# The output projection one tile later, and expert lists counted by matmul instead of by running additions

## What was changed

TensorE computes the output projection three steps behind the scores, no longer two, and ahead of the other late work of the step; it uses one PSUM bank (6) for it and bank 7 for the gate logits, where it had two banks by turns and a part of bank 5. The reading of a tile's attention output (LAG_O) stays two steps behind. ScalarE and VectorE take some operations of the next pair's normalization in other steps. VectorE finds the best eight (top8) in step 5 and marks them in step 0 of the next round, where it did so in steps 6 and 7. GpSimd's additions are gone: the counts of each tile are made after the stage by matmul against a column of ones, and the counts of the tiles ahead by one more matmul against a constant matrix (earlier_h); ScalarE subtracts from the capacity as it reads. The selection takes all 128 rows with zeros in the other expert's half, where it took 64.

```diff
 LAG_PROBS = 1
-LAG_OUT = 2
+LAG_O = 2
+LAG_OUT = 3
 LAG_RES = 3
...
+                    q, t = tile_at(p, m, LAG_OUT)
+                    if live(q):
+                        wait(pe, "oT_done", TILES, q, t + 1)
+                        wait(pe, "res_done", TILES, q, t)
+
+                        nc.tensor.matmul(bank[6][:, :], oT[:, t % 2, :], w_out_hi[:, :], start=True, stop=False)
+                        nc.tensor.matmul(bank[6][:, :], oT[:, t % 2, :], w_out_lo[:, :],
+                                         start=False, stop=True).then_inc(S("out_ps"), 1)
+
+                    if live(q):
+                        wait(pe, "logits_done", TILES, q, t)
+                        nc.tensor.matmul(bank[7][:, 0:E], oT[:, t % 2, :], w_out_gate_hi[:, :],
+                                         start=True, stop=False)
+                        nc.tensor.matmul(bank[7][:, 0:E], oT[:, t % 2, :], w_out_gate_lo[:, :],
+                                         start=False, stop=True).then_inc(S("logits_ps"), 1)
...
-                    q, t = tile_at(p, m, LAG_OUT)
-                    if live(q):
-                        wait(pe, "oT_done", TILES, q, t + 1)
-                        wait(pe, "res_done", TILES, q, t - 1)
-
-                        nc.tensor.matmul(bank[6 + t % 2][:, :], oT[:, t % 2, :], w_out_hi[:, :], start=True, stop=False)
-                        nc.tensor.matmul(bank[6 + t % 2][:, :], oT[:, t % 2, :], w_out_lo[:, :],
-                                         start=False, stop=True).then_inc(S("out_ps"), 1)
...
+            def sums_of(first, end, at):
+                for n in range(first, end):
+                    last = nc.tensor.matmul(bank[at][:, n:n + 1],
+                                            chosen_all[:, 2 * n:2 * n + 2, :].rearrange("p e t -> p (e t)"), one_h[:, :],
+                                            start=True, stop=True)
+                last.then_inc(S("list_sums_ps"), 1)
+
+            def earlier_of(first, end, at):
+                nc.tensor.matmul(bank[at][:, first:end], earlier_h[:, :], tile_sum[:, first:end],
+                                 start=True, stop=True).then_inc(S("list_sums_ps"), 1)
 
             def rows_of(n, at):
                 two = bass.ds(n * 2, 2)
-                rows = bank[at][:, 0:LROW]
-                nc.tensor.matmul(rows, chosen_all[:, two, :].rearrange("p e t -> p (e t)"), upto_h[:, :],
-                                 start=True, stop=False)
-                nc.tensor.matmul(rows, before_all[:, two, :].rearrange("p e t -> p (e t)"), ones_h[:, :],
-                                 start=False, stop=True).then_inc(S("list_rows_ps"), 1)
+                nc.tensor.matmul(bank[at][:, 0:LROW], chosen_all[:, two, :].rearrange("p e t -> p (e t)"), upto_h[:, :],
+                                 start=True, stop=True).then_inc(S("list_rows_ps"), 1)
...
             pe.wait_ge(S("chosen_done"), PAIRS)
-            pe.wait_ge(S("before_done"), ALL_TILES - 1)
+            sums_of(0, 3, 0)
             for n in range(3):
                 rows_of(n, (2, 6, 4)[n])
+            sums_of(3, E // 2, 1)
+            pe.wait_ge(S("list_summed"), 1)
+            earlier_of(0, 3, 0)
             for n in range(3):
-                select(n, n, ((2, 3), (6, 7), (4, 5))[n])
+                select(n, n, (3, 7, 5)[n])
+            pe.wait_ge(S("list_summed"), 3)
+            earlier_of(3, E // 2, 1)
+            pe.wait_ge(S("list_summed"), 4)
             tokens_in(0, 0)
...
+            def choose(q):
+                if isinstance(q, int) and q == 0:
+                    dve.wait_ge(S("dummy_stored"), 16 * 3 * (DUMMY // P))
+                wait_apart(dve, ("top8_done", 1, q, 1))
+                for s in range(TILES):
+                    last = nc.vector.match_replace(l_left[:, s, :], top8[:, s, :], l_cen[:, s, :], TAKEN)
+                last.then_inc(S("l_left_done"), 1)
+                wait(dve, "l_left_done", 1, q, 1)
+                nc.vector.tensor_scalar(chosen_all[:, :, bass.ds(q * TILES, TILES)],
+                                        l_left[:, :, :].rearrange("p t e -> p e t"), 0.5 * TAKEN, None,
+                                        ALU.is_lt).then_inc(S("chosen_done"), 1)
...
+                            if isinstance(p, int) and p == PAIRS:
+                                choose(PAIRS - 1)
...
+                    if m == 0 and live(p - 2):
+                        choose(p - 2)
...
-                    if m == 7 and live(p - 1):
-                        wait(pool, "chosen_done", 1, p - 1, 1)
-                        for s in range(TILES):
-                            if isinstance(p, int) and p == PAIRS and s == TILES - 1:
-                                continue
-                            wait(pool, "before_done", TILES, p - 1, s)
-                            nc.gpsimd.tensor_tensor(before_all[:, :, bass.ds((p - 1) * TILES + (s + 1), 1)],
-                                                    before_all[:, :, bass.ds((p - 1) * TILES + s, 1)],
-                                                    chosen_all[:, :, bass.ds((p - 1) * TILES + s, 1)], ALU.add
-                                                    ).then_inc(S("before_done"), 1)
-
             rounds(pool, body)
```

More of the change, by code:

```diff
@@ L113, in attention_router_moe @@
         upto_h = sb("upto_h", [P, LROW], BF16)
-        ones_h = sb("ones_h", [P, LROW], BF16)
+        one_h = sb("one_h", [P, 1], BF16)
         ramp_h = sb("ramp_h", [P, CAP], BF16)
@@ L121, in attention_router_moe @@
         chosen_all = sb("chosen_all", [P, E, ALL_TILES], BF16)
-        before_all = sb("before_all", [P, E, ALL_TILES], BF16)
-        list_rows = sb("list_rows", [P, 3, LROW + 1], BF16)
+        tile_sum = sb("tile_sum", [P, E // 2], BF16)
+        left_at = sb("left_at", [P, E // 2])
+        earlier_h = sb("earlier_h", [P, P], BF16)
+        list_rows = sb("list_rows", [P, 3, 2, LROW + 1], BF16)
         list_ends = sb("list_ends", [P, 3, 2])
@@ L217, in attention_router_moe @@
         l_left = sb1("l_left", [P, TILES, E])
-        ramp_f = sb1("ramp_f", [P, HALVES, P])
+        ramp_f = sb1("ramp_f", [P, HALVES + 1, P])
         zeros = l_left[:, :, :].rearrange("p t e -> p (t e)")
@@ L370, in _ @@
                 load_x(0, m)
-            sp.dma_start(ramp_f[:, :, :], const[5:7, :, :].rearrange("c p n -> p c n")).then_inc(S("route_loaded"), 16)
+            sp.dma_start(ramp_f[:, :, :], const[5:8, :, :].rearrange("c p n -> p c n")).then_inc(S("route_loaded"), 16)
             sp.wait_ge(S("zeros_ready"), 1)
@@ L507, in _ @@
             pe.wait_ge(S("const_loaded"), 16 * CONST_LOADS)
-            pe.wait_ge(S("const_done"), 5)
+            pe.wait_ge(S("const_done"), 7)
             def body(p):
@@ L532, in body @@
                     if live(q1):
[L533 to L540, removed]
                         if m == 5:
@@ new lines, in body @@
+                    if live(q):
[4 more added lines that the diff above has]
+                                         start=False, stop=True).then_inc(S("logits_ps"), 1)
+                    q, t = tile_at(p, m, LAG_PROBS)
@@ new lines, in body @@
+                    if live(q):
+                        if t == 0:
+                            wait(pe, "v_done", 1, q, 1)
+                        wait(pe, "probsT_done", TILES, q, t + 1)
+                        wait(pe, "o_read", TILES, q, t)
+                        for i in range(t // 2 + 1):
+                            last = nc.tensor.matmul(bank[5][:, P * (t % 2):P * (t % 2 + 1)],
+                                                    v_sb[:, t % 2, i, :, :].rearrange("p w c -> p (w c)"),
+                                                    probsT[:, t % 2, P * i:P * (i + 1)],
+                                                    start=(i == 0), stop=(i == t // 2))
+                        last.then_inc(S("o_ps"), 1)
@@ new lines, in body @@
+                    if live(q1):
+                        if m == 4:
+                            wait(pe, "c_norm_done", 1, q1, 1)
+                            wait(pe, "x_gate_read", 2, q1, 2)
+                            for i in range(JT):
+                                last = nc.tensor.transpose(bank[0][:, P * i:P * (i + 1)],
+                                                           c_norm[:, 2 * i:2 * i + 2, :].rearrange("p t c -> p (t c)"),
+                                                           ident[:, :])
+                            last.then_inc(S("chT_ps"), 1)
@@ L587, in body @@
[L587 to L591, removed]
-                                         start=True, stop=False)
-                        nc.tensor.matmul(bank[5][:, 2 * P:2 * P + E], oT[:, t % 2, :], w_out_gate_lo[:, :],
-                                         start=False, stop=True).then_inc(S("logits_ps"), 1)
@@ L595, in body @@
[L595 to L606, removed]
@@ L622, in select @@
                 for r in range(2):
```

(126 more changed lines are left out.)

6 lines of the change are left out of this document (2 added, 4 removed).

## The program it belongs to

```python
# x: 16 sequences x 512 tokens x 512; attention in a latent of 64, then a layernorm
c = x @ W_to_kv.T @ W_compress.T
ch = layernorm(c) * ln_gamma + ln_beta
q, k, v = rope(ch @ W_q.T), rope(ch @ W_k.T), ch @ W_v.T
o = softmax(causal(q @ k.T / 8)) @ v
z = o @ W_comp2lat.T
x = layernorm(x + z @ W_to_kv + z @ W_out_res.T + b_out_res)
# mixture of experts: 8192 tokens, 64 experts, the best 8 each, at most 256 tokens for an expert
probs = softmax(x @ gate_w.T)
top_w, top_i = top_k(probs, 8)
pos = rank of the token among the tokens of the same expert      # by a running count
xg[e] = tokens of expert e with pos < 256                        # 256 x 512
y[e] = (silu(xg[e] @ w_gate[e]) * (xg[e] @ w_up[e])) @ w_down[e]
x = layernorm(x + sum over the chosen experts of top_w * y)
```

## Where the time went without the edit

| | |
|---|---|
| median of 3 runs | 1163.94 us (1161.82 to 1164.68) |
| the profiled execution's own time | 1163.65 us |
| its span | 1161.9 us |
| TensorE matmul busy | 910.1 us (78%) |
| VectorE busy | 834.4 us (72%) |
| ScalarE busy | 680.4 us (59%) |
| GpSimd busy | 686.5 us (59%) |
| mean granted clock of TensorE | 0.902 |

### Its profile

One profiled execution on the slowest core, in us unless ns is written; L12 is line 12 of the kernel. 1 busy time (PEld: TensorE's weight loads), 2 busy tenths in 40 slices (PEclk: granted clock), 3 DMA queues, 4 the chain that ended last, 5 costly groups with the idle time before them and its releaser, 6 DMA issues.

```text
span 1161.9 us, 23466 instructions
## 1 busy us (share of the span) xinstructions
PE 910.1 (78%) x6186; PEld 808.2 (70%) x6186; DVE 834.4 (72%) x2036; ACT 680.4 (59%) x1282; POOL 686.5 (59%) x936
## 2 busy tenths in 40 slices
PE   4888788688764399999999999999999999910000
PEld 4666676576653299999999999999999999910000
DVE  3367777677685688787878787878787877527775
ACT  0267767666776266666666666666666666514343
POOL 0145756655667436666666666666666666436554
PEclk9899998898898599999999999999999999965555
DMA  8358668758596389999999999999999999689999
GB/s 296 109 200 304 238 229 309 259 196 312 194 324 244 108 264 280 272 282 273 284 275 281 274 280 275 278 274 285 275 280 275 279 271 289 128 215 405 407 407 351
DMA packets 123960, 313.17 MB, mean 270 GB/s; under 512 B 21776, under 2 KB 22928, under 8 KB 114704
## 3 DMA queue, kind: packets, MB, share of 16 engines
q1 hardware_dynamic: 95248, 241.40, 59.7%
q0 software_dynamic: 28672, 71.32, 25.9%
HBM read 208.28 MB, written 104.40 MB: 269 GB/s over the span
## 4 chain that ended last, share of the span: by engine, by line
PE 63%; POOL 10%; DVE 10%; issue 5%; DMA 5%; ACT 3%; SPq 2%; POOLq 0%; DVEq 0%; ACTq 0%
PE bank L665 32%; PE bank L681 15%; PE bank L641 5%; PE bank L573 2%; POOL before_all L1263 2%; PE bank L602 2%; PE bank L527 2%; DMA out<-x_sb 2%; ACT x_sb L1176 2%; DMA w_gu<-running_sum_odd 2%; DVE oT L785 2%; POOL f_shift L1326 2%; POOL c_rstd L1217 1%; POOL f_rstd L1323 1%; DVE l_left L855 1%
## 5 line engine op out<-in xcount | busy, mean ns | idle before, releaser
L665 PE MATMUL bank<-xgT_lo,gu_hi 128*128 128x256 f32 x1024 | 296.4, 289 | 0.0
L665 PE MATMUL bank<-xgT_hi,gu_lo 128*128 128x256 f32 x1024 | 290.7, 284 | 0.0
L665 PE MATMUL bank<-xgT_hi,gu_hi 128*128 128x256 f32 x1024 | 290.6, 284 | 0.0
L665 PEld LDWEIGHTS bank<-xgT_lo,gu_hi 128*128 128x128 f32 x1024 | 197.0, 192 | 5.4
L665 PEld LDWEIGHTS bank<-xgT_hi,gu_lo 128*128 128x128 f32 x1024 | 197.5, 193 | 2.4
L665 PEld LDWEIGHTS bank<-xgT_hi,gu_hi 128*128 128x128 f32 x1024 | 197.1, 192 | 0.0
L1275 POOL DMA_INDIRECT xg<-token_table,rows_get x128 | 140.7, 1099 | 70.9 <-issue 42.7
L1107 ACT CAST xgT_hi<-bank 128x512 fp32r<-128x512 f32 x128 | 69.0, 589 | 187.8 <-PE bank L641 187.8
L926 DVE TENSOR_TENSOR gu_lo<-w_gu,gu_hi 128x2048 fp32r<-128x2048 f32 x64 | 146.8, 2293 | 37.2 <-ACT gu_hi L1113 30.7
L1285 POOL DMA_INDIRECT running_sum_odd<-x_sb,rows_put x64 | 122.5, 1915 | 41.6 <-issue 31.6
L1113 ACT CAST gu_hi<-w_gu 128x2048 fp32r<-128x2048 f32 x64 | 122.7, 1917 | 0.0
(11 more groups left out here) (163 smaller groups left out, 2142.9 us busy)
## 6 DMA issues: line engine op xcount, KB each, us to landing
w_gu<-w_experts SPq DMA_DIRECT2D x64, 1024.0 KB, 6.1
w_dn<-w_experts SPq DMA_DIRECT2D x64, 512.0 KB, 6.9
xT_sb<-xT SPq DMA_DIRECT2D x8, 2048.0 KB, 10.3
x_sb<-x SPq DMA_DIRECT2D x64, 256.0 KB, 3.7
running_sum_odd<-zero_rows SPq DMA_DIRECT2D x16, 1024.0 KB, 5.3
token_table<-x_sb SPq DMA_DIRECT2D x64, 256.0 KB, 2.1
running_sum<-x_sb SPq DMA_DIRECT2D x64, 256.0 KB, 2.6
x_sb<-running_sum SPq DMA_DIRECT2D x32, 512.0 KB, 7.8
```

The lines of the kernel that those rows point to most:

```text
L665: last = nc.tensor.matmul(bank[2 + 4 * r + u][:, CAP * f:CAP * (f + 1)], w[:, r, at:at + P], t[:, r, k, :], start=(k == 0 and i == 0), sto ...
```

## Timing with the edit

Change in run time: -3.0%.

The kernel with the change took 1129.18 us (median of 4 runs, 1125.09 to 1130.16), the kernel before 1163.13 us on the same chip. The ratio is 0.9701, with a 95% interval of 0.9673 to 0.9729: 34 us faster. The profiled executions have spans of 1161.9 and 1126.8 us, 35.1 us apart.

The account below looks back on a forecast made before the run. The prediction took a chain crossing engines, not one full engine, to bound the attention stage. Terms 30 (six full rounds) + 4 (drained round) + 1 (first live) + 0 (end) + 1.7 (experts), about 37 us, gave 1127 us, range 1110 to 1148.

Parts of the forecast that it names:

- Five us a round: Attention stage: additions (5.5 us, about 6 with handover) go; all parts together credited 5 us a round, 30 over six full rounds.
- The choice, 1 us: End of the attention stage: the last choice no longer waits for exponentials and sums, 1 us.
- The projection, 1 us in the first live round and an unpriced relief elsewhere: Attention stage: projection's slack gives the first live round about 1 us; TensorE no longer waits for the same step's subtraction.
- TensorE as the next bound: Attention rounds: TensorE's 34.30 us busy become the next bound, so only 5 us a round are credited.
- The end of the stage, nothing won: Attention stage's end: 4 us of additions and 1 of choice go; products cost 3.5, two copies and a product 1.5.
- The expert stage, 1.7 us: Expert stage: one product goes in each of 29 pairs, half of 0.12 us at twice the clock, 1.7 us.
- The way to end slower: Attention stage: one projection bank makes TensorE and VectorE wait, 0.8 us at 64 tiles, 51 us: about 1178; slower 0.04.

## Afterwards

### Why the prediction was right, and where its steps were not

The forecast was 1127 us, in a range of 1110 to 1148; 1129.18 us were measured. Direction and size hold, but the way to them misses in one large step.

**The main cause.** Most of the 34 us comes from two parts that are worth more together than apart: GpSimd no longer adds up the counts, and VectorE no longer marks the best eight at the end of a round. With the counts by matmul alone the kernel took 1149.05 us (14.5 us under the kernel before in the same comparison), with the move of the choice alone 1159.52 (4.7 under), with both 1132.29 (31.2 under). Some 5 us of the counts' share lie behind the last choice, where the lists are made and used (779.4 us before, 774.3 with the counts by matmul alone). The projection three tiles behind, with the moved normalization steps, adds the last 3.1, close to the noise.

**Five us a round.** The prediction read 5.5 us of additions in the chain of a 42 us round, 6 with the handover, and took 5 us a round for all parts together. They brought 17.1 us in four middle rounds, 4.3 each, so the term was close. But the additions' removal alone brought 2.7 (41.8 to 39.1), in the fastest of its runs: the marks and the writing of the choice, 1.57 and 0.60 us just ahead of the first addition on the chain, stayed, and now stood in the way of the next round's row maximum and of the projection's input. This is the step that failed: the chain was read as if what lay ahead of the removed link were harmless.

**The choice, 1 us.** It was credited by itself only for the last pair, and there that is about right: with only the last choice put back late the kernel took 3.3 us more, of which its trace places 1.2 ahead of that choice. For the rounds it had no price of its own. It is worth 16.8 us where the additions are gone and the projection is two tiles behind, 15.5 us in the whole change, some 12 of these in the rounds. The 5 us a round, read from the length of the additions, happened to fit what their removal and the move of the choice brought together; in that the size of the forecast is luck.

**The projection, 1 us in the first live round and an unpriced relief elsewhere.** By c_rstd, the reciprocal root that starts once a round, the first live round fell from 36.8 us (62.3 to 99.1) to 35.8 (64.0 to 99.8). That fits, but cannot be told from chance: with only the counts by matmul changed, which touches no step of that round, it took 35.2. Elsewhere the wait for the projection's input in the same step, 9.6 us in two rounds before, did go, but 6.8 us of waiting for the transposed probabilities took its place. With this part left out the kernel took 3.1 us more.

**TensorE as the next bound.** The prediction took TensorE's 34.30 us as the next bound of a round. That bound itself moved: with fewer pauses the same products took 32.10 us, at a granted clock of 0.95 instead of 0.92. The round of 37.3 us ended 5 us above even that, so no single engine bounds it yet.

**The end of the stage, nothing won.** Close: from the start of the last choice to the first expert product the kernel before takes 20.9 us (382.52 to 403.45) and the changed one 20.2 (354.14 to 374.29). One term in it was wrong: the 29 one-column products were priced at 0.12 us each, 3.5 in all, from a product of 129 columns. They took 0.75 us in the chain, 26 ns each; from start to start they are 28 ns apart. The Trainium skill, TensorE: Matmul & The Clock Gate, section "Wait — 56ns, not 53.3ns?", says that products start about 25 ns apart at the least, however few columns they have; this trace agrees, with its 28 ns. So from the end of the last choice to the first reading of a list passed 1.75 us where it had been 4.6. Of the 2.8 us won, the longer work on the first lists took back 0.6 and the gathering of the first rows 1.5 (from its first issue to its end 10.2 us, before 8.7): that wait is a DMA's, and ends the chain just ahead of the expert stage in both traces.

**The expert stage, 1.7 us.** 4.3 us came. The term counted one product of 0.06 us in each pair of experts. It left out the selection over 64 rows: the first selecting product started 0.21 us behind the product ahead of it, and 0.12 us behind with the selection over all 128 rows; with what follows, 0.12 us went for each pair, 3.4 us for 28. The kernel that keeps the old lists with the new schedule still shows 0.21, the one with the new lists and the old schedule 0.12. The Trainium skill, TensorEngine Tiling (Array Packing), section "Key Properties", says that a change of the tiling mode drains TensorE; the longer gap ahead of the 64-row products is in line with it, though no run here changed the rows of the selection and nothing else.

**The way to end slower.** With one bank for the projection, TensorE and VectorE were to wait for each other at each of 64 tiles, 0.8 us each time, a price with no row behind it. VectorE did wait for the projection, but 1.6 us in a whole round (249.6 to 286.9 us), and TensorE shows no wait for VectorE's reading of that bank in the two rounds ahead of it.

### What to carry to other kernels

A link of the chain is worth less than its length when what stands ahead of it on the same chain can block the same consumers: ask for each consumer what it would wait for next, and move that too. Work of an in-order engine that nothing needs soon, like the marks here, belongs behind the first operations of the next round, which feed other engines, and not ahead of them. Parts that each bring little can bring much together (14.5 and 4.7 us alone, 31.2 together), so drop none of them after a trial by itself.

### What the runs showed of the hardware

Four selecting products over 64 rows between products over 128 cost 0.12 us more than the same four over 128 rows. Of these, 0.09 us stood ahead of the first one, which started 0.21 us and not 0.12 behind the product ahead of it. One-column products with weights of 128 by 128 followed each other every 28 ns. And the same 200 products or so of a round took between 30.7 and 34.6 us in these kernels, with granted clocks from 1.00 down to 0.87: rows of windows from the kernel with the counts by matmul and the choice moved, and from the one with only the choice moved,

```profile
175.70:212.60 36.90, 30.74 (x201) 24.36 (x200) 30.99 (x90) 28.04 (x81) 21.59 (x47) 1.00 0.86 291
```

```profile
221.30:262.30 41.00, 34.59 (x202) 27.52 (x202) 29.32 (x90) 28.52 (x81) 25.20 (x56) 0.87 0.78 263
```

The longer round has the lower clock, and the 3.9 us more of TensorE's busy time are nearly all of the 4.1 us by which it is longer. Two neighbouring rounds of the first of these kernels differ in the same way: 30.74 us busy at 1.00 in a round of 36.9, and 33.29 at 0.91 in one of 38.7. Whether the lower clock is the cause of the longer round or follows from its pauses, these runs do not tell.
